# A graph network on one core: attention exponentials written to PSUM, attention scalars taken beside the layer norm, and reordered loads and stores

## The edit

The exponentials `att` move from SBUF to PSUM (banks 1 and 3); the turned windows and the picked sources have one bank each instead of two. The attention scalars are computed from the rows before the norm: their weights are multiplied by a centring matrix once, and the products are scaled by the reciprocal deviation afterwards. The node rows and source parts are stored with node number `p * 49 + b`, and the edge words are recomputed to match. The first table uses three staging buffers instead of two and 14 halves ahead of the sort's turns instead of 12. The constants with the tile and element numbers are loaded behind the weights, and the last table halves are spread otherwise between the DMA hops of the edge lists.

```diff
+        centring = sb("centring", [D, D], F32)
...
-        att = wbuf[:, a0 + 512:a0 + 768].rearrange("p (k u h) -> p k u h", k=4, h=H)
...
-            return NB if l == 0 and q < 2 else 0 if l == 0 else (NB if q < 2 else 0) + len(range(q, 2 * NB, 4))
+            first = len(range(q, 2 * NB, 3)) if q < 3 else 0
+            return first + l * len(range(q, 2 * NB, 4))
         def store_table(sp, l):
             tv = table.rearrange("(b p r) f -> b p (r f)", p=P, r=R)
...
+            for n in range(2 * NB):
+                b, h, q = n // 2, n % 2, n % (3 + l)
+                w = TH * TC - (D if h else 0)
+                k = h * TH + TH - 1
+                sp.wait_ge(bank_emptied[k % TB], b * (2 * TH // TB) + (emptied(k, l) + 1))
+                sp.dma_start(tv[b, :, h * TH * TC:h * TH * TC + w], stages[q][:, 0:w]).then_inc(half_row_stored[q], 16)
...
-            q = (2 * b + h) % (4 if l else 2)
-            wait(act, half_row_stored[q], 16 * (b if l == 0 else stores(0, q) + (2 * b + h) // 4))
+            q = (2 * b + h) % (3 + l)
+            wait(act, half_row_stored[q], 16 * (l * stores(0, q) + (2 * b + h) // (3 + l)))
...
-        BEFORE = 12
+        BEFORE = 14
...
-        def picked(k):
-            return bank(2 + k % 2, GB * HP)
+        def picked():
+            return bank(2, GB * HP)
+
+        def attention(k):
+            return bank((1, 3)[k % 2], GB * H).rearrange("p (u h) -> p u h", h=H)
         def summed(k, u):
             return bank(4 + k % 2 * 2 + u // 4)[:, u % 4 * P:u % 4 * P + ZW]
         GA = [range(g, min(g + 4, NB)) for g in range(0, NB, 4)]
         NA = len(GA)
+        HALVES = (range(0, 24), range(24, NB))
+        SCALED = (range(0, 32), range(32, NB))
+
+        def scalars(b, n):
+            return bank(2 if b < 32 else 7)[:, b % 32 * 2 * H:(b % 32 + n) * 2 * H]
...
-            sp.dma_start(tile_no, consts[:, C_T:C_T + CB]).then_inc(tile_numbers_loaded, 16)
...
+            sp.dma_start(tile_no, consts[:, C_T:C_T + CB]).then_inc(tile_numbers_loaded, 16)
+            sp.dma_start(element, consts[:, C_I:C_CEN]).then_inc(tile_numbers_loaded, 16)
             sp.dma_start(wh[0:D, :, :], W.rearrange("h f u -> f h u")).then_inc(attention_weights_loaded, 16)
             sp.dma_start(mrg[:, :, :], merge.rearrange("(c q) o -> q c o", q=P)).then_inc(attention_weights_loaded, 16)
+            sp.dma_start(centring[:, :], consts[0:D, C_CEN:C_END]).then_inc(attention_weights_loaded, 16)
...
-            sp.wait_ge(alpha_copied, NA)
-            sp.dma_start(node_rows.rearrange("(b p) f -> p b f", p=P), x2).then_inc(node_rows_stored, 16)
+            sp.wait_ge(alpha_copied, 2)
+            sp.dma_start(node_rows.rearrange("(p b) f -> p b f", b=NB), x2).then_inc(node_rows_stored, 16)
             sp.wait_ge(parts_ready, 1)
-            sp.dma_start(source_parts.rearrange("(b p) f -> p b f", p=P), asrcb).then_inc(parts_stored, 16)
+            sp.dma_start(source_parts.rearrange("(p b) f -> p b f", b=NB), asrcb).then_inc(parts_stored, 16)
             sp.wait_ge(parts_stored, 16)
-            sp.dma_start(srcb.rearrange("n (b f) -> n b f", f=HP), source_parts.rearrange("(b n) f -> n b f", n=WIN)).then_inc(parts_loaded, 16)
+            sv = source_parts.rearrange("(q n b) f -> q n b f", q=8, n=WIN)
+            for q in range(8):
+                sp.dma_start(srcb.rearrange("n (b q f) -> n q b f", q=8, f=HP)[:, q, :, :], sv[q]).then_inc(parts_loaded, 16)
             sp.wait_ge(residual_blank, 1)
-            rows = node_rows[0:(NG - 1) * 2 * P, :].rearrange("(g q r n) f -> q n g r f", q=8, r=2, n=WIN)
-            rest = node_rows[(NG - 1) * 2 * P:NB * P, :].rearrange("(q r n) f -> q n r f", r=2, n=WIN)
+            nv = node_rows.rearrange("(q r n b) f -> q r n b f", q=4, r=2, n=WIN)
             xv = x2w[:, 0:NG * 2 * D].rearrange("p (g r f) -> p g r f", r=2, f=D)
             for q in range(8):
                 for r in range(2):
-                    sp.dma_start(xv[q * WIN:q * WIN + WIN, 0:NG - 1, r, :], rows[q, :, :, r, 0:D]).then_inc(residual_loaded, 16)
+                    sp.dma_start(xv[q * WIN:q * WIN + WIN, 0:NG - 1, r, :], nv[q % 4, r, :, q // 4:2 * (NG - 1):2, 0:D]).then_inc(residual_loaded, 16)
             for q in range(4):
-                sp.dma_start(xv[q * WIN:q * WIN + WIN, NG - 1, :, :], rest[q, :, :, 0:D]).then_inc(residual_loaded, 16)
+                for r in range(2):
+                    sp.dma_start(xv[q * WIN:q * WIN + WIN, NG - 1, r, :], nv[q, r, :, NB - 1, 0:D]).then_inc(residual_loaded, 16)
...
-                V.tensor_scalar(dst_word, type_words.bitcast(I32), (1 << SPLIT) - 1, None, ALU.bitwise_and).then_inc(source_parts_ready, 1)
+                link(V.tensor_scalar(dst_word, type_words.bitcast(I32), (1 << SPLIT) - 1, None, ALU.bitwise_and))
+                link(V.tensor_scalar(cols_x.bitcast(I32), dst_word, 7, None, ALU.arith_shift_right))
+                yield 2 * CB
+                link(V.tensor_scalar(dst_word, dst_word, P - 1, None, ALU.bitwise_and))
+                V.scalar_tensor_tensor(dst_word, dst_word, float(NB), cols_x.bitcast(I32), ALU.mult, ALU.add).then_inc(source_parts_ready, 1)
...
-            layer_end(1)
+            dve.wait_ge(groups_summed[1], NK1)
...
-            link(V.scalar_tensor_tensor(xs, hs, 0.0, xs, ALU.max, ALU.add))
+            for blocks in HALVES:
+                part = slice(blocks[0], blocks[-1] + 1)
+                link(V.tensor_tensor(hs[:, part, :], ps[:, 0:NB * D].rearrange("p (b f) -> p b f", f=D)[:, part, :], hs[:, part, :], ALU.add))
+                V.scalar_tensor_tensor(xs[:, part, :], hs[:, part, :], 0.0, xs[:, part, :], ALU.max, ALU.add).then_inc(x1_ready, 1)
+            dve.wait_ge(x1_ready, 2)
+            y1 = ring[:, 0:NB * D].rearrange("p (b f) -> p b f", f=D)
+            link(V.tensor_reduce(stat[:, 0, 0:NB], xs, AX.X, ALU.add))
+            link(V.scalar_tensor_tensor(y1, stat[:, 0, 0:NB, None].to_broadcast([P, NB, D]), -1.0 / D, xs, ALU.mult, ALU.add))
+            link(V.tensor_tensor(hs, y1, y1, ALU.mult))
+            link(V.tensor_reduce(stat[:, 1, 0:NB], hs, AX.X, ALU.add))
+            V.tensor_scalar(stat[:, 1, 0:NB], stat[:, 1, 0:NB], 1.0 / D, EPS, ALU.mult, ALU.add).then_inc(variance_ready[0], 1)
             V.memset(x2[:, :, D:D + 1], 1.0)
-            normed(0, xs, x2[:, :, 0:D], ring[:, 0:NB * D].rearrange("p (b f) -> p b f", f=D), NB).then_inc(x1_ready, 1)
-            for g, blocks in enumerate(GA):
-                n = len(blocks)
-                z = bank(6 + g % 2, n * 2 * H).rearrange("p (b h) -> p b h", h=2 * H)
-                dve.wait_ge(alpha_product, g + 1)
-                V.tensor_copy(x2[:, blocks[0]:blocks[0] + n, D + 1:RW], z[:, :, H:2 * H])
-                V.tensor_copy(asrc[:, blocks[0]:blocks[0] + n, :], z[:, :, 0:H]).then_inc(alpha_copied, 1)
-
-
-            dve.wait_ge(alpha_copied, NA)
+            dve.wait_ge(deviation_ready[0], 1)
+            link(V.reciprocal(stat[:, 3, 0:NB], stat[:, 2, 0:NB]))
+            V.tensor_tensor(x2[:, :, 0:D], y1, stat[:, 3, 0:NB, None].to_broadcast([P, NB, D]), ALU.mult)
+            for k, blocks in enumerate(SCALED):
+                n, part = len(blocks), slice(blocks[0], blocks[-1] + 1)
+                z = scalars(blocks[0], n).rearrange("p (b h) -> p b h", h=2 * H)
+                scale = stat[:, 3, part, None].to_broadcast([P, n, H])
+                dve.wait_ge(alpha_product, len([1 for g in GA if g[0] <= blocks[-1]]))
+                V.tensor_tensor(x2[:, part, D + 1:RW], z[:, :, H:2 * H], scale, ALU.mult)
+                V.tensor_tensor(asrc[:, part, :], z[:, :, 0:H], scale, ALU.mult).then_inc(alpha_copied, 1)
+
+
+            dve.wait_ge(alpha_copied, 2)
...
-                                        att[:, g, :, None, :].to_broadcast([P, GB, WIN, H]), ALU.mult).then_inc(weights_made, 1)
+                                        attention(u - 2)[:, :, None, :].to_broadcast([P, GB, WIN, H]), ALU.mult).then_inc(weights_made, 1)
...
-                        V.tensor_reduce(sco[:, g, :, :], picked(g).rearrange("p (k c h) -> p k h c", c=PARTS, h=H),
+                        V.tensor_reduce(sco[:, g, :, :], picked().rearrange("p (k c h) -> p k h c", c=PARTS, h=H),
...
-            act.dma_start(element, consts[:, C_I:C_END]).then_inc(edges_loaded, 16)
...
             n = halves_by(WEIGHTS)
+            empty(act, 0, xs, n, n + 2)
...
-            act.wait_ge(first_nodes_ready, 1)
-            act.dma_start(first_nodes.rearrange("a (q h) -> q (a h)", q=P), first_ends).then_inc(first_nodes_stored, 16)
             act.wait_ge(tile_edges_stored, 16)
             for a, row in enumerate((first_key, last_key, head_max[:, 0:CB], later_max)):
                 act.dma_start(row, edge_rows[a:a + 1, :]).then_inc(tile_edges_flat, 16)
-            empty(act, 0, xs, n, n + 4)
+            act.wait_ge(first_nodes_ready, 1)
```

(81 more changed lines are left out.)

## The computation

```python
# N = 6250 nodes of D = 64 numbers, 206250 edges (src, dst, type), R = 65 types, H = 8 heads
def rgcn_layer(x, src, dst, edge_type, W, Wl):
    xw = einsum('nd,rdh->rnh', x, W)
    msg = xw[edge_type, src]                      # one row of 64 for each edge
    norm = 1 / max(count of (dst, edge_type), 1)
    return relu(segment_sum(msg * norm, dst) + x @ Wl)

def gat(x, edges, W, a, merge_kernel):            # edges = (src, dst)
    h = einsum('nf,hfu->nhu', x, W)
    alpha_src, alpha_dst = einsum(h, a_src), einsum(h, a_dst)      # N x 8 each
    scores = leaky_relu(alpha_src[src] + alpha_dst[dst], 0.2)
    att = exp(clip(scores, -2, 2))
    out = segment_sum(h[dst] * (att / segment_sum(att, src)[src]), src)
    return leaky_relu(merged heads of out @ merge_kernel, 0.2)

x = layernorm(x + rgcn_layer(rgcn_layer(x, ..., W1, Wl1), ..., W2, Wl2))
x = layernorm(x + gat(x, ...))
```

## Where the time went without the edit

| what | before |
|---|---|
| time, median of three | 7464.53 us |
| the profiled execution, its own time / its span | 7480.61 us / 7478.8 us |
| GpSimd busy | 5028.9 us, 67% of the span |
| VectorE, TensorE, ScalarE busy | 3289.6, 3636.8, 906.3 us |
| attention gathers (L1506) | 1632, 1675.9 us busy, mean 1027 ns; 940/947/2009 ns min/median/max |
| idle time ahead of these gathers | 465.8 us, 387.0 of it "issue" |
| gathers of the two layers (L529) | 3232, 3180.3 us busy, mean 984 ns |
| VectorE in 5165 to 7340 us | 1274.30 us busy of 2175.00 |
| VectorE's multiply of windows by exponentials (L1149) | 252, 307.2 us busy, mean 1219 ns |
| last sums of the second layer end | 5036.2 us |
| attention scalars, 13 groups of 4 blocks | a group every 2.81 us from 5072.5 to 5107 us |
| source scalars, stored and landed | 5109.56 us, then 28.78 us |

### Its profile

The page is one execution under the profiler, slowest core; times in us unless marked ns, Lnnn a source line. Parts: engine busy times, 40 slices in busy tenths (PEclk is TensorE's granted clock), DMA queues, the critical chain, the costliest instruction groups (busy, mean ns, idle before and its releaser), DMA issues.

```text
span 7478.8 us, 90716 instructions
## 1 busy us (share of the span) xinstructions
PE 3636.8 (49%) x18697; PEld 3125.7 (42%) x18698; DVE 3289.6 (44%) x10487; ACT 906.3 (12%) x2063; POOL 5028.9 (67%) x5477
## 2 busy tenths in 40 slices
PE   6773444444333369333333333334555555555555
PEld 4443333333333345333333333333555555555555
DVE  7984444555222234222222222224555555555555
ACT  5540000000000036000000000001111111111112
POOL 0018777777777730777777777774777777777772
PEclk9775555555555579555555555555555555555556
DMA  6450111111111159111111111114111111111112
GB/s 245 188 198 22 24 25 25 25 24 25 26 26 26 26 190 391 26 26 26 26 26 26 26 26 26 26 23 36 29 29 28 28 28 28 28 28 28 29 28 18
DMA packets 239488, 399.56 MB, mean 53 GB/s; under 512 B 133279, under 2 KB 135021, under 8 KB 214052
## 3 DMA queue, kind: packets, MB, share of 16 engines
q0 software_dynamic: 155648, 167.22, 10.6%
q1 hardware_dynamic: 81944, 223.43, 8.6%
q10 hardware_dynamic: 1548, 5.42, 0.2%
HBM read 183.22 MB, written 212.52 MB: 53 GB/s over the span
## 4 chain that ended last, share of the span: by engine, by line
POOL 46%; issue 21%; DMA 18%; PE 6%; DVE 5%; POOLq 2%; SPq 1%; ACT 1%; DVEq 0%; ACTq 0%
POOL ring L529 29%; POOL ring L1506 16%; DMA ring<-message_table,arena 11%; DMA ring<-node_rows,wbuf 5%; PE ps L437 4%; DVE arena L710 2%; DVE arena L711 2%; POOLq L523 2%; DMA message_table<-arena 1%; POOLq L1500 1%; PE ps L1479 1%; ACT arena L397 0%; POOL tick L1504 0%; DMA source_parts<-ohr 0%; PE ps L1428 0%
## 5 line engine op out<-in xcount | busy, mean ns | idle before, releaser
L529 POOL DMA_INDIRECT ring<-message_table,arena x3232 | 3180.3, 984 | 923.2 <-issue 755.9
L555 PE MATMUL ps<-ring,ohr 128*128 x6656 | 1526.8, 424 | 2571.8 <-SPq L538 2564.6
L555 PEld LDWEIGHTS ps<-ring,ohr 128*128 128x128 f32 x6656 | 1450.9, 330 | 2655.7 <-issue 2655.7
L543 DVE TENSOR_SCALAR ohr<-cst,arena 128x128 f32<-128x128 f32 x3328 | 909.4, 368 | 2857.3 <-PE ps L555 2856.8
L1506 POOL DMA_INDIRECT ring<-node_rows,wbuf x1632 | 1675.9, 1027 | 465.8 <-issue 387.0
L1451 PE MATMUL ps<-ring,ohr 128*128 x4032 | 925.2, 421 | 94.4 <-DVE ohr L1149 94.4
L1451 PEld LDWEIGHTS ps<-ring,ohr 128*128 128x128 f32 x4032 | 878.9, 330 | 163.5 <-issue 163.5
L1442 PE MATMUL ps<-identb,wbuf 128*16 128x128 bf16 x2016 | 257.2, 308 | 891.3 <-DVE wbuf L1141 891.3
L1177 DVE TENSOR_TENSOR arena<-arena,ps 128x65 f32 x2016 | 449.3, 223 | 487.4 <-issue 232.4
L527 POOL TENSOR_TENSOR tick<-tick 1x1 f32<-1x1 f32 x404 | 92.4, 229 | 832.1 <-DMA message_table<-arena 825.4
L437 PE MATMUL ps<-wbuf,xrT 64*128 64x352 f32 x2352 | 561.5, 545 | 18.4 <-ACT arena L397 17.2
(11 more groups left out here) (224 smaller groups left out, 1736.4 us busy)
## 6 DMA issues: line engine op xcount, KB each, us to landing
message_table<-arena SPq DMA_DIRECT2D x74, 1056.0 KB, 4.0
message_table<-arena SPq DMA_DIRECT2D x74, 1024.0 KB, 4.0
ring<-message_table,arena POOLq DMA_INDIRECT x3232, 2.4
ring<-node_rows,wbuf POOLq DMA_INDIRECT x1632, 2.4
message_table<-x2w SPq DMA_DIRECT2D x24, 1056.0 KB, 5.1
message_table<-ohr SPq DMA_DIRECT2D x24, 1024.0 KB, 5.4
wbuf<-in_L_gnn_W SPq DMA_DIRECT2D x4, 1040.0 KB, 10.3
node_rows<-x2w SPq DMA_DIRECT2D x1, 1788.5 KB, 22.8
```

Source lines behind the costliest of these rows:

```text
L529: nc.gpsimd.indirect_dma_start(ring[:, t % RB * D:t % RB * D + D], None, table, bass.IndirectOffsetOnAxis(ap=idx1[:, t:t + 1], axis=0),).t ...
L543: ins = nc.vector.tensor_scalar(ohr[:, h * GB + k, :], iota, rel[:, bass.ds(j * GB + k, 1)], weight[:, bass.ds(j * GB + k, 1)], ALU.is_equ ...
L555: ins = pe.matmul(ps[:, bass.ds(bins[k], D)], ohr[:, h * GB + k, :], ring[:, bass.ds(slots[k], D)], start=False, stop=False, skip_group_ch ...
```

## A guess before measuring

GpSimd's indirect DMAs were taken to set the pace in all three gathering stages. Gains of 93 (loop), 46 (before attention) and 13 us (first table) make 152: 7464.5 - 152 = 7312, rounded up to 7316 us; range 7265 to 7375.

## Timing with the edit

The kernel now needs 2.2% less time.

The changed kernel takes 7300.06 us (median of four, 7295.48 to 7303.75) against 7463.17 us of before (four runs, 7458.25 to 7464.55): 163 us less, a ratio of 0.9782 with a 95% interval of 0.9769 to 0.9795. The forecast was 7316 us in a range of 7265 to 7375.

The account below looks back on a forecast made before the run.

Parts of the forecast that it names:

- The main cause: Attention loop: with the exponentials in PSUM, most of the gathers' excess of about 130 us over their median goes.
- The loop's limit on the gain: Attention loop: VectorE needs 2000 to 2100 us for 252 batches against 2183 now, so only 93 us reach the end.
- The single PSUM banks: Attention loop: one bank each for windows and picks costs nothing, since picks came behind the sums anyway.
- the feared way to a slower kernel: Attention loop: tighter bank turns lengthen VectorE's batch from 8.2 to 9.3 us, total 7567 us; slower given 0.03.
- Between layer two and the loop: Second layer to attention: earlier scalars and a node-row store of about 7 instead of 23 us gain 46 us.
- The 5 us of waiting for the deviation: Second layer to attention: some 5 us of waiting counted in the scalars' end near 5078 instead of 5107 us.
- The term that was too small: Before the attention loop: SyncE's residual loads, which held GpSimd until 5163.76 us, were said to remain.
- The first table: Start of the kernel: last halves cost about 4 us each with three buffers, 6.3 with two; gain 13 us.
- The sort: First-table stage: it fills most of this stage and was said to stay.
- the loop's term: Attention loop: the 93 us counted as gain from shorter gathers.
- the other two: Gains of 46 us between the second layer and attention and 13 us at the first table.

## Afterwards

### Why the prediction was right

**The main cause.** The multiplication of windows by exponentials read both inputs from SBUF, and a gather that GpSimd started while it ran stood still until about its end. With one input in PSUM the 252 multiplications last as long as before, but the 1632 gathers take 946 instead of 1027 ns on average. In the trace of before the 226 gathers that start inside a multiplication are 128.5 us longer in sum than 944 ns each, in the changed kernel's 235 such gathers 0.2 us. Putting the exponentials alone back into SBUF cost 78 us (7378.1 against 7300.1 us); moving them alone into PSUM in the old kernel brought 82 us (7379.3 against 7461.2 us). That is half of the 163 us, and the rival, that something else in the change shortened the gathers, falls with the two runs. The Trainium skill, "SBUF — State Buffer", section "Who interferes with whom", says that a VectorE instruction with two SBUF inputs contends with a GpSimd instruction that reads SBUF. The trace agrees: the gather's row names `wbuf` in SBUF among its inputs, and a gather took 1.45 us with 0.63 us of overlap where the multiplication had two SBUF inputs, and 0.94 us where one of them lay in PSUM.

**The loop's limit on the gain.** The prediction gave the loop 93 us of the gathers' excess of 130, because VectorE needs 2000 to 2100 us for its 252 batches and the loop took 2183. That step was right; the 93 itself follows from no sum, since 2100 us would leave 83 and 2000 us the whole 130. From the release after the first 16 gathers to the last one it is 2043.7 instead of 2182.8 us, 139 less, but VectorE's last addition ended 55.9 instead of 14.2 us after the last gather's start. What is left is 97 us in the two profiled executions, and 78 to 82 us by the medians with this one part changed. With one VectorE instruction of 0.22 us fewer in each batch (the leaky relu left out) the changed kernel took 7243.3 us, 57 us less, and GpSimd no longer waited for sums: in the changed loop the limit is VectorE's round, its work and the waits inside it not told apart.

**The single PSUM banks.** Windows and picks with one bank each instead of two were said to cost nothing; the feared way to a slower kernel was that they lengthen VectorE's batch to 9.3 us. The old kernel with two banks each and exponentials in PSUM gained 82 us, and the exponentials are worth 78 in the changed kernel. A batch took 8.33 us on average in both. The last addition of a sum ends 2134.5 us after the first gather there and 2124.7 us in the changed kernel, and 8.4 of these 9.8 us are GpSimd's shorter pause at the start: nothing lost.

**Between layer two and the loop.** Predicted 46 us, measured 57.5 in the traces. The attention scalars, taken beside the norm instead of behind it, were forecast to be done 42 us after the last sums; the store was issued after 38.5, where before it was 71. The 5 us of waiting for the deviation in that forecast didn't come. Of the 71 us before, 10.8 were no work at all: a VectorE step on 128x49 numbers took 11.02 us and ended with GpSimd's clearing of memory, where a step of that size takes 0.19 us elsewhere. In the changed kernel the step that meets the clearing takes 0.39 us. No run changes the scalars alone, so their part is read from the two traces. The first gathers were released 6.1 us after the store's issue (7 predicted, 22.9 before). The term that was too small is the pause of GpSimd after its first 16 gathers, which the forecast left unchanged because of SyncE's residual loads: it fell from 13.6 to 5.4 us. Issuing SyncE's loads takes as long as before (24.3 against 24.8 us), but they start once the source parts have landed, and these landed after 4.2 instead of 28.8 us. With the old row order put back, it was 33.2 us, the release took 27.0 us and the pause 12.6. So rows in one piece for each partition shorten both.

**The first table.** Predicted 13 us by the third staging buffer, measured 22.5 in the two profiled executions, up to 30 in three more traces with the same first stage. This is the step that missed in its reason: the last table halves were priced at 6.3 us each with two buffers against 4 with three. But 6.3 us is the round of two halves: the last stores of before follow each other 3.2 us apart on average, the last four of the changed kernel 2.2 to 2.8. With two buffers put back and the rest left, the time from the sort's end to the whole table grew only from 54 to 58 us, against 77 us before. The larger part, 19 us, came from leaving two halves fewer behind the sort, spreading them between the list hops, and the order of the loads, which no run tells apart. The sort, said to stay, ended at 454.3 us against 453.8 in the two profiled executions, at 447 to 450 us in the other three traces, and at 460.7 us with two buffers. So the whole table came 10 to 18 us later with two buffers, near the 13, but mostly because the sort ended later: that this figure fits is luck.

**The sum.** 13 + 46 + 93 = 152 us against 163 us by the medians; the two traces, 177 us apart, have 22.5 + 57.5 + 97.4. By the medians the loop's term was 11 to 15 us too large, and by the traces the other two were 9.5 and 11.5 us too small, so the misses offset each other in part.

### What to carry to other kernels

Where GpSimd issues gathers without a pause, look at the spread of their durations and not only at the mean: here a median of 947 ns with a maximum of 2009 was the sign that another engine stopped some of them, and the timeline named the instruction. Moving one input of that instruction into PSUM cost VectorE nothing and took 131 us out of the gathers. Before counting such a gain in full, add up the next engine's round, since it can take over once the first is faster; here it kept about 40 us.

### What the runs showed of the hardware

- Two VectorE instructions of the same size and speed (1219 and 1213 ns) differ only in the place of one input. A gather that starts while the one with two SBUF inputs runs is longer by the overlap less about 0.13 us (226 gathers, 128.5 us in sum); with one input in PSUM it isn't (235 gathers, 0.2 us).
- A VectorE TENSOR_SCALAR on 128x49 numbers that started while GpSimd cleared memory in SBUF took 11.02 us and ended with the clearing; clear of it the same took 0.19 us. Other VectorE instructions beside the same clearing kept their 3.4 us.
- A store of 1.79 MB to device memory took 6 us with 14 KB of each partition in one piece and 23 to 27 us with pieces of 292 bytes (1.79 MB over 49 rows in each of 128 partitions).
- Gathers of 292-byte rows took as long in both orders of the table (946 and 949 ns, landing after 2.5 us).
- With the same first stage the kernel came to the end of the first sort anywhere between 447 and 454 us in four traces; a difference of 7 us in one stage between two traces needs a third.
